# Attention sum of a graph network: one-hots made on ScalarE in place of VectorE

**Profiler page.** The page is one execution under the profiler, slowest core; times in us unless marked ns, Lnnn a source line. Parts: engine busy times, 40 slices in busy tenths (PEclk is TensorE's granted clock), DMA queues, the critical chain, the costliest instruction groups (busy, mean ns, idle before and its releaser), DMA issues. The chain is left out here.

```text
span 12625.6 us, 143297 instructions
## 1 busy us (share of the span) xinstructions
PE 7066.3 (56%) x29033; PEld 4892.1 (39%) x29033; DVE 6571.8 (52%) x9566; ACT 2670.8 (21%) x5123; POOL 8118.4 (64%) x8162
## 2 busy tenths in 40 slices
PE   5477777777777776015555725333333533333398
PEld 4344444444444443005554213333333333333243
DVE  6588888888888887559998011111111111111212
ACT  0255555555555554101110001000000100000000
POOL 0377777777777776477777644777776477777600
PEclk9788888888888888556666966555555655555599
DMA  1355555555555556626665823111111311111176
GB/s 20 81 154 154 153 154 154 155 152 152 155 155 153 153 155 130 22 61 196 195 195 192 376 86 131 26 26 26 26 26 33 131 26 26 26 26 26 30 262 235
DMA packets 1020785, 1463.64 MB, mean 116 GB/s; under 512 B 507950, under 2 KB 723470, under 8 KB 1001729
## 3 DMA queue, kind: packets, MB, share of 16 engines
q1 hardware_dynamic: 635506, 1077.46, 27.5%
q0 software_dynamic: 284800, 382.51, 12.0%
q10 hardware_dynamic: 100368, 2.41, 0.9%
HBM read 947.67 MB, written 513.96 MB: 116 GB/s over the span
## 5 line engine op out<-in xcount | busy, mean ns | idle before, releaser
L1606 POOL DMA_INDIRECT l2s_got<-rel_d,all_grel x3232 | 3073.9, 951 | 1402.5 <-issue 863.0
L1623 PE MATMUL l2s_ps<-l2s_got,l2s_oh 128*128 128x65 f32 (+1 forms) x6464 | 1469.9, 420 | 2574.9 <-DMA l2s_got<-rel_d,all_grel 2574.9
L1623 PEld LDWEIGHTS l2s_ps<-l2s_got,l2s_oh 128*128 128x128 f32 x6464 | 1406.0, 330 | 2639.5 <-issue 2639.5
L896 PE MATMUL edge_z<-edge_w,edge_feats 128*128 128x512 f32 x3232 | 2008.2, 707 | 583.7 <-PEq L893 569.4
L1644 DVE TENSOR_TENSOR l2s_oh<-l2s_iota,all_dloc 128x1024 f32<-128x1024 f32 x404 | 494.7, 1225 | 3524.4 <-DVEq L1649 3524.0
L816 POOL DMA_INDIRECT rows_d<-edge_rows,edge_place x1624 | 1706.1, 1051 | 701.1 <-issue 491.6
L1306 POOL DMA_INDIRECT count_d<-counts_list_val,counts_list_idx x1568 | 1662.3, 1060 | 541.9 <-issue 515.6
L808 POOL DMA_INDIRECT edge_gath<-h_d,edge_idx x1624 | 1618.1, 996 | 494.9 <-issue 494.9
L1413 PE MATMUL at_ps<-at_msg,at_oh 128*128 128x128 f32 x3520 | 738.3, 395 | 695.8 <-PEq L1409 695.8
L899 PE MATMUL edge_z<-edge_products,edge_oh_dstT 128*128 x3232 | 1102.2, 427 | 0.0
L899 PEld LDWEIGHTS edge_z<-edge_products,edge_oh_dstT 128*128 128x128 f32 x3232 | 703.0, 218 | 955.5 <-issue 955.5
(11 more groups left out here) (398 smaller groups left out, 8355.7 us busy)
## 6 DMA issues: line engine op xcount, KB each, us to landing
at_rows<-rows_d SPq DMA_DIRECT2D x444, 528.0 KB
count_d<-edge_zero SPq DMA_DIRECT2D x202, 994.0 KB
l1s_cnt<-count_d SPq DMA_DIRECT2D x49, 3136.0 KB, 16.3
ch_cnt<-count_d SPq DMA_DIRECT2D x49, 1600.0 KB, 6.4
rel_d<-l2t_out SPq DMA_DIRECT2D x100, 768.0 KB, 3.2
ch_cnt<-count_d SPq DMA_DIRECT2D x49, 1536.0 KB, 6.1
edge_drow<-loc_d SPq DMA_DIRECT2D x203, 256.0 KB
edge_lrow<-low_d SPq DMA_DIRECT2D x203, 256.0 KB
```

The lines of the kernel that those rows point to most:

```text
L896: pe.matmul(z[p % 2][:, t, :], feats[q][:, j * P:(j + 1) * P], w[:, :], start=True, stop=False, skip_group_check=True)
L1606: pool.indirect_dma_start(out=got[k % RING][:, j, 0:cols], out_offset=None, in_=table, in_offset=bass.IndirectOffsetOnAxis(ap=index[:, w:w ...
L1623: ins = pe.matmul(ps_flat[:, bass.ds(blocks[j], wide)], oh[q][:, j, :], got[r][:, j, 0:wide], start=False, stop=True, skip_group_check=True)
```

**Timings so far.**

| what | us |
|---|---|
| median time | 12631.5 |
| profiled execution | 12627.11 |
| its span | 12625.6 |
| attention sum, first VectorE instruction | 5613.94 |
| first and last first-item accumulation (219 steps apart) | 5632.54, 6869.92 |
| one group on average, (6869.92 - 5632.54) / 219 | 5.65 |
| busy from 5640 to 6860, 1220 us: VectorE | 1153.03 |
| the same: ScalarE | 152.19 |
| the same: TensorE matmuls | 723.62 |
| the same: GpSimd | 921.90 |

**Computes.**

```python
alpha = segment_softmax(alpha, i, N_NODES)      # (edges, 4 heads)
msg = out_j * alpha[:, :, None]                 # (edges, 4 heads, 64)
aggr = jax.ops.segment_sum(msg, i, num_segments=N_NODES)
out = aggr.mean(1) + bias
```

**Change tried.** ScalarE makes the one-hots of a group as Relu(1 - (iota + loc)^2), where `loc` is now the block's base minus the edge's place, so that the bracket is one where they meet and at most zero elsewhere. Eight Square instructions write `apart`, one Relu writes `oh`. In each step ScalarE does this for the group one ahead. VectorE's comparison is gone. TensorE waits for `onehot` as well; VectorE returns a one-hot buffer when the sum of its group is there.

```diff
+        apart = [t.sb(f"apart{q}", [P, G, P]) for q in TWO]
...
+                def one_hots(q):
+                    s.wait_ge(placed, 1).then_inc(placed, -1)
+                    s.wait_ge(oh_free, 1).then_inc(oh_free, -1)
+                    for n in range(G):
+                        ins = s.activation(apart[q][:, n, :], iota[:, :], ACT.Square, bias=loc[q][:, n:n + 1])
+                    ins.then_inc(squared, 1)
+                    s.wait_ge(squared, 1).then_inc(squared, -1)
+                    s.activation(oh[q][:, :, :], apart[q][:, :, :], ACT.Relu, bias=1.0, scale=-1.0).then_inc(onehot, 1)
+
+                s.sem_inc(oh_free, 2)
                 s.sem_inc(til_free, 4)
                 s.sem_inc(blk_free, 2)
                 for r in TWO:
                     list_tiles(r * GS, r)
+                s.wait_ge(iota_kept, 1)
+                one_hots(0)
                 with Loop(nc, s, GROUPS) as it:
                     for r in range(4):
                         w0 = (it * 4 + r) * GS
                         list_tiles(w0 + 2 * GS, (r + 2) % 4)
                         s.wait_ge(blk_free, 1).then_inc(blk_free, -1)
                         s.copy(blk[r % 2][:, :], net.row_bsrc[:, bass.ds(w0, GS)]).then_inc(blk_listed, 1)
+                        one_hots(1 - r % 2)
...
+                        pe.wait_ge(onehot, 1).then_inc(onehot, -1)
                         pe.wait_ge(messaged, 1).then_inc(messaged, -1)
...
                     v.tensor_tensor(
                         loc[q][:, :].rearrange("p (g t) -> p g t", t=SPAN),
+                        net.bsrc[:, bass.ds(w0, GS)].unsqueeze(2).to_broadcast([P, GS, SPAN]),
                         rows[r][:, :, :, OUTJ + HEADS],
-                        net.bsrc[:, bass.ds(w0, GS)].unsqueeze(2).to_broadcast([P, GS, SPAN]),
                         ALU.subtract).then_inc(placed, 1)
                     v.tensor_copy(wts_ps[:, :, :, :], wts[r][:, :, :, :]).then_inc(kept, 1)
-                    v.wait_ge(placed, 1).then_inc(placed, -1)
-                    v.tensor_tensor(oh[q][:, :, :], iota[:, None, :].to_broadcast([P, G, P]),
-                                    loc[q][:, :].unsqueeze(2).to_broadcast([P, G, P]), ALU.is_equal)
...
-                v.tensor_copy(iota[:, :], net.iota[:, :])
+                v.tensor_copy(iota[:, :], net.iota[:, :]).then_inc(iota_kept, 1)
...
                         v.wait_ge(summed, 1).then_inc(summed, -1)
+                        v.sem_inc(oh_free, 1)
```

More of the change, by code:

```diff
@@ L1351, in attention_sum @@
             sem(x) for x in ("kept", "weighted", "placed", "messaged", "summed", "added"))
+        iota_kept, squared, onehot, oh_free = (sem(x) for x in ("iota_kept", "squared", "onehot", "oh_free"))
         ps_free, rows_free, til_free = (sem(x) for x in ("ps_free", "rows_free", "til_free"))
```

**Effect.** Change in run time: +0.48%.

The kernel took 12692.47 us, the median of five runs (12672.88 to 12696.48), against 12631.5 before: a ratio of 1.0048 with a 95% interval of 1.0033 to 1.0062. It is slower by about 61 us.

The account below looks back on a forecast made before the run. Bound: GpSimd's scatter, then two groups' turn of list, fetch and one-hots; four groups take 23.5 us, 0.21 more a group over 219 steps is 46 us, less 7.2 slack 39: 12670 us, range 12618 to 12735.

Parts of the forecast that it names:

- its sum: Attention sum: 0.21 us more a group over 219 steps is 46 us, less the slack 39 us, giving 12670 us.
- No gain from VectorE's relief: VectorE's loop: taking a comparison of about 1.2 us a group off VectorE mostly lengthens its 0.43 us wait; no gain.
- the ring of matmuls, accumulation and message: Attention loop: matmuls, VectorE's add and the next message form a cycle without the one-hots; a group takes 5.65 us.
- The ring of list, fetch, one-hots, list: ScalarE and SyncE: list g+2 waits for group g's one-hots; two groups need 10.9 us, 12.2 with a table load.
- The prediction's way to the other side: Fetch lands sooner or squares overlap more; lists keep under 5.65 us a group, time stays 12631 us; within 0.2%: 0.40.
- the loaded pair: Two groups with a 1.28 us table load before ScalarE's list copy, once in four groups: 12.2 us against 11.3.
- the one case at the stage's start: Tile list to first use of its rows, 5615.70 to 5622.92: 7.2 us, used for the fetch.
- The slack: Attention sum's end: VectorE's closing add at 6875.2, GpSimd's scatter at 6882.4; 7.2 us between them.
- the range: Whole kernel's forecast time: 12618 to 12735 us.
- the point: Whole kernel's forecast time: 12670 us, against 12631 before; chance of slower 0.57.

**Why the prediction was right, and where its sum was off.**

**The cause.** The kernel is slower because the tile lists, by which SyncE fetches a group's rows, now stand in ScalarE's queue behind the one-hots of a group whose rows must have come first, with a table load of 1.28 us ahead of one list in four. Before, a list was copied some 20 us ahead of the first use of its rows, now some 8. VectorE waited 200.4 us for rows in the stage, where it had waited 6.6. When the lists alone were copied two groups sooner, the kernel took 12638.8 us beside 12637.2 of the kernel before; when the table load alone was moved behind the list, it took 12632.0 beside 12632.1. When the old kernel, with its comparison on VectorE, copied the list of each group only after the comparison of the group two before it, it lost 127 us. The sum of the waits for rows alone is not the loss: with the load behind the list VectorE still waited 151.4 us, and a group took 5.62 us beside 5.65 before, as the comparison of 1.22 us a group was gone from VectorE. What decides is how far two groups' turn of list, fetch and one-hots goes over the 11.3 us that two groups took before.

**No gain from VectorE's relief: right.** The prediction said that GpSimd's scatter ends the stage and that matmuls, add and message form a ring without the comparison, so that its removal would only lengthen a wait. With the lists copied two groups sooner, taking the comparison of 1.22 us off VectorE brought a group from 5.65 to 5.54 us only, VectorE's mean wait ahead of its first accumulation grew from 0.25 to 1.15 us (the prediction had read 0.43 from the last group alone), and the time stayed where it was. The Trainium skill, in Perfetto Trace Analysis, section Optimizing Scalar/DVE Operations, says that moving work to ScalarE may make sense if VectorE is saturated. VectorE was busy for 1153 of 1220 us before, and here it did not help: high busy time was not the limit, the ring of matmuls, accumulation and message and the end of GpSimd's scatter were.

**The ring of list, fetch, one-hots, list: right in kind.** The prediction said that two groups cannot pass faster than one turn of this ring. It was put at 10.9 us for two groups, 12.2 where a table load stands ahead of the list, against the 11.3 that two groups took anyway. Measured in the changed kernel, two groups took 12.59 us on average where the load stood between the rows of the first and the list for the third, and 11.35 us from two groups further on, where it did not. With the load moved behind the list, every pair took 11.1 to 11.3 us, 3.6 to 3.7 from the rows to the list and 7.5 to 7.7 from the list to the next rows. So the ring without the load came closer to the old 11.3 us than the prediction had it. The prediction's way to the other side, a fetch that lands sooner or squares that overlap more, did not come: both were longer than it assumed.

**The size of the loaded pair was too small.** From the rows to the copy of the list the prediction had 0.2 + 3.3 + 1.28 = 4.8 us. The changed kernel has 5.04, in the turn shown (6207.78 to 6212.82) and on average: a square took 377 ns and not under 330, eight of them 2.18 us in place of 2.0, and the difference and the handovers took the rest. From the copy to the next rows it had 7.4 us, from the one case at the stage's start; in the loop it was 7.55 on average. Four groups took 23.94 us (12.59 and 11.35) where 23.5 were predicted; over the whole loop a group took 6.005 us, which made the loop some 78 us longer ((6.005 - 5.65) x 219) and not 46.

**The slack was too small as well.** The slack is what VectorE's longer loop could hide behind GpSimd. The prediction took 7.2 us, the distance from VectorE's end to the end of GpSimd's last instruction. But the next stage began 8.43 us after that instruction, while after VectorE's end it begins within 0.47. What the longer loop could hide was 15.63 - 0.47 = 15.2 us. So 77.2 us more on VectorE's way through the stage, less 15.2, made 62.0 where 46 less 7.2 made 39. The two errors partly cancelled, which was luck; the time, 12692 us, fell inside the range, 22 us above the point.

**The table load's price.** The load took 1283 ns in the profile's row, 1.31 us from the Relu's end at 6211.51 to the copy at 6212.82, and made the pair 1.24 us longer. The Trainium skill, in ScalarE: Activation LUTs, section What ACT_TABLE_LOAD costs, gives about 1283 ns for the load and about 1380 more for a drain at every switch to another set. The load agrees; the drain does not show here, where a load at the loop's seam cost 1.3 us in all, and no run tells whether that load switches to another set.

**What to carry to other kernels.**

Before work is put on an idle engine, look at what else stands in its queue: a small copy that runs far ahead may be what feeds the transfers, and behind a long instruction with a wait it loses its lead. The idle engine's share (152 of 1220 us before) says nothing of that; follow what each of its small outputs releases, and how early it must come. If the work must go there, copy the lists farther ahead or move the seam of the loop; either won back the whole loss here.

**What was not expected.**

Where ScalarE's loop begins decides between 12692 and 12632 us, with the same instructions in the same order, as many table loads (56) and one list copy more: in these traces the load comes ahead of the first copy of each trip, and 1.28 us of it ahead of the tile list was worth 60 us in 55 trips.

An end of the stage on GpSimd costs more than an end on VectorE. After GpSimd's last scatter the next stage's VectorE began 8.43 us later in three kernels (6882.38 to 6890.81 before, 6883.09 to 6891.52 with the lists copied two groups sooner, 6870.54 to 6878.97 with the load behind the list), and 0.47 us after VectorE's closing add in the two slower ones, the changed kernel and the old one with late lists. What fills the 8 us is open.
